# Four graph-attention layers on eight cores: the third layer's row is spread by DMA instead of by TensorE transposes

### What is the reference?

```python
h = relu(layernorm(x)); x = x + L0(h, adj)   # one head, leaky ReLU 0.1, softmax over neighbours, ELU
h = relu(layernorm(x)); x = x + L1(h, adj)   # 8 heads of q.k attention under the mask, relu, Wo
h = relu(layernorm(x)); x = x + L2(h, adj)
h = relu(layernorm(x)); x = x + L3(h, adj)   # 8 heads of q.k attention, gated with x
# x: 16 graphs x 512 nodes x 256, adj: 16 x 512 x 512

def L2(x, adj):                              # the third layer, which the change touches
    h = (x @ W).reshape(b, n, 8, 32)
    s_i = einsum('bnhd,hd->bnh', h, a[:, :32])
    s_j = einsum('bnhd,hd->bnh', h, a[:, 32:])
    e = leaky_relu(s_i[:, :, None] + s_j[:, None], 0.2)
    alpha = softmax(where(adj, e, -inf), axis=2)
    return elu(einsum('bijh,bjhd->bihd', alpha, h).reshape(b, n, 256))
```

### What was edited?

The four transposes of a `bc` step are gone; SyncE issues one DMA per head that reads the head's row of `rows` from its one partition and writes it to all 128 partitions, into one of three places per graph that are free at that time (two halves of `hn`, one half of `ez`). The edge steps read that copy in SBUF instead of the score bank, and `bc` steps no longer take a turn in the score banks. The matmul of `rows` now yields 104 rows instead of 40: s_j, -s_i, and s_j again on 40 partitions, so that one maximum and one subtraction make both rows. The compare is of -s_i with s_j without the steep factor; the ScalarE form applies it in its scale. The table of steps, the movers, the edge letters (from `daadddda`, `ddaddada` to `ddaddadd` twice) and the shifts by engine are all new.

```diff
-EDGES = {4: "daadddda", 5: "ddaddada"}
+EDGES = {4: "ddaddadd", 5: "ddaddadd"}
...
-SCORE_BANKS = users("sc", "bc", "ga")
+SCORE_BANKS = users("sc", "ga")
...
+        spread = [[z[:, 0:2, :], z[:, 2:4, :], e[:, 2:4, :]] for z, e in zip(hn, ez)]
...
+                if kind == "bc":
+                    h = step[2]
+                    sp.wait_ge(S["rows_ready"], done("rows_ready", ("rows", v)))
+                    sp.wait_ge(S["ht_made"], done("ht_made", ("ht", v, 1)))
+                    if h >= 3:
+                        last = ("bc", v, h - 3)
+                        event = "ramp_ready" if ramps(last) else "edges_ready"
+                        sp.wait_ge(S[event], done(event, last))
+                    row = rows[g][32 + h:33 + h, :].rearrange("p (o n) -> p o n", o=1).broadcast_to([1, P, N])
+                    sp.dma_start(spread[g][h % 3], row)\
+                        .then_inc(spread_by_dma[g][h % 3], 16)
...
-                    act.wait_ge(S["bc_made"], done("bc_made", step))
+                    act.wait_ge(S["cols_ready"], done("cols_ready", ("cols", v)))
+                    act.wait_ge(spread_by_dma[g][h % 3], 16 * (h // 3 + 1))
                     for t in range(NT):
-                        ins = sc.activation(dst[:, t, :], pscore[turn(step, SCORE_BANKS) % 3][:, :], ACT.Relu,
-                                            scale=-1.0, bias=steep_sj[g][:, t, h:h + 1])
+                        ins = sc.activation(dst[:, t, :], spread[g][h % 3], ACT.Relu,
+                                            scale=-STEEP, bias=steep_sj[g][:, t, h:h + 1])
...
-                    vec.tensor_reduce(top[0:8, 12:13], bank[0:8, :], axis=AX_X, op=ALU.max)
-                    vec.tensor_reduce(top[32:40, 12:13], bank[0:8, :], axis=AX_X, op=ALU.max).then_inc(link_dve, 1)
+                    vec.tensor_reduce(top[0:40, 12:13], bank[64:104, :], axis=AX_X, op=ALU.max).then_inc(link_dve, 1)
                     dve.wait_ge(link_dve, w.next_link())
-                    vec.tensor_scalar(rows[g][0:8, :], bank[0:8, :], top[0:8, 12:13], None,
-                                      op0=ALU.subtract).then_inc(link_dve, 1)
-                    dve.wait_ge(link_dve, w.next_link())
-                    vec.tensor_scalar(rows[g][32:40, :], bank[32:40, :], top[32:40, 12:13], None,
-                                      op0=ALU.add).then_inc(S["rows_ready"], 1)
+                    vec.tensor_scalar(rows[g][0:40, :], bank[0:40, :], top[0:40, 12:13], None,
+                                      op0=ALU.subtract).then_inc(S["rows_ready"], 1)
...
-                        dve.wait_ge(S["bc_made"], done("bc_made", step))
-                        row = pscore[turn(step, SCORE_BANKS) % 3]
+                        dve.wait_ge(S["cols_ready"], done("cols_ready", ("cols", v)))
+                        dve.wait_ge(spread_by_dma[g][h % 3], 16 * (h // 3 + 1))
                         for t in range(NT):
-                            ins = vec.scalar_tensor_tensor(out=dst[:, t, :], in0=row[:, :],
-                                                           scalar=steep_sj[g][:, t, h:h + 1],
+                            ins = vec.scalar_tensor_tensor(out=dst[:, t, :], in0=spread[g][h % 3],
+                                                           scalar=edge_sj[g][:, t, h:h + 1],
                                                            in1=edge_t[g][:, t, :], op0=ALU.is_lt, op1=ALU.mult)
...
-                        last = mm(bank[0:40, :], wa[:, c, :], hts[:, c, :], start=c == 0, stop=c == DC - 1)
+                        last = mm(bank[0:104, :], wa[:, c, :], hts[:, c, :], start=c == 0, stop=c == DC - 1)
...
-                if kind == "bc":
-                    h = step[2]
-                    pe.wait_ge(S["cols_ready"], done("cols_ready", ("cols", v)))
-                    dst = score_bank(step)
-                    for t in range(NT):
-                        last = nc.tensor.transpose(dst[:, P * t:P * t + P],
-                                                   steep_si[g][:, t, h:h + 1].broadcast_to([P, P]), ident[:, :])
-                    last.then_inc(S["bc_made"], 1)
```

More of the change, by code:

```diff
@@ L65 @@
 TABLE = """
[L66 to L95, removed]
@@ L96 @@
-tr:7.15 sc:7.21 sc:7.22 tr:7.16 tr:7.17 sc:7.23 sc:7.24 sc:7.25 tr:7.18 tr:7.19 gate:6.1 tr:7.20 tr:7.21 sc:7.26
-sc:7.27 pv:7.1 sc:7.28 tr:7.22 tr:7.23 no:7.0 tr:7.24 tr:7.25 sc:7.29 sc:7.30 sc:7.31 tr:7.26 tr:7.27 ga:7.0 ri:7.1
-tr:7.28 tr:7.29 rb:7.1 cn:7.0 pv:7.2 tr:7.30 pv:7.3 tr:7.31 no:7.1 ga:7.1 cn:7.1 gate:7.0 gate:7.1
+w0:0 ht:0.0 stats:0 ht:0.1 v0:0.0 v0:0.1 s2:0 mask:0 norm:0 v0:0.2 ht:1.0 ht:1.1 stats:1 e:0.0 e:0.1 v0:0.3 lk:0.0
+norm:1 v0:1.0 mask:1 e:0.2 v0:1.1 tr:0.0 v0:1.2 tr:0.1 s2:1 e:0.3 pv0:0.0 e:1.0 tr:0.2 e:1.1 e:1.2 lk:1.0 pv0:0.1
@@ new lines @@
+elu:0.0 pv0:0.2 bias:0 tr:0.3 elu2:0.0 pv0:0.3 elu:0.1 tr:1.0 elu2:0.1 stats:2 v0:1.3 tr:1.1 pv0:1.0 tr:1.2 pv0:1.1
+pv0:1.2 ht:2.0 ht:2.1 e:1.3 qk:2.0.0 norm:2 qk:2.0.1 elu:1.0 tr:1.3 vp:2.0 pv0:1.3 ad:0 elu:1.1 elu2:1.0 vp:2.1 wa:0
+sc:2.0 sc:2.1 sc:2.2 sc:2.3 elu2:1.1 lk:0.1 tr:2.0 sc:2.4 sc:2.5 tr:2.1 stats:3 tr:2.2 qk:2.1.0 sc:2.6 tr:2.3 tr:2.4
+sc:2.7 sc:2.8 sc:2.9 tr:2.5 qk:2.1.1 sc:2.10 tr:2.6 tr:2.7 sc:2.11 sc:2.12 maskt:0.0 sc:2.13 pv:2.0 tr:2.8 tr:2.9
+norm:3 sc:2.14 tr:2.10 sc:2.15 tr:2.11 sc:2.16 tr:2.12 sc:2.17 sc:2.18 tr:2.13 tr:2.14 ht:3.0 sc:2.19 ht:3.1 sc:2.20
@@ new lines @@
+sc:2.21 tr:2.15 ri:2.0 tr:2.16 sc:2.22 qk:3.0.0 sc:2.23 tr:2.17 tr:2.18 sc:2.24 qk:3.0.1 rb:2.0 tr:2.19 sc:2.25
+sc:2.26 pv:2.1 tr:2.20 sc:2.27 tr:2.21 tr:2.22 tr:2.23 no:2.0 sc:2.28 sc:2.29 tr:2.24 tr:2.25 sc:2.30 sc:2.31 pv:2.2
+sc:3.0 tr:2.26 tr:2.27 ri:2.1 tr:2.28 sc:3.1 tr:2.29 sc:3.2 rb:2.1 tr:2.30 tr:2.31 sc:3.3 sc:3.4 pv:2.3 sc:3.5
+no:2.1 tr:3.0 sc:3.6 sc:3.7 tr:3.1 sc:3.8 y:2.0 y:2.1 stats:4 sc:3.9 tr:3.2 qk:3.1.0 tr:3.3 qk:3.1.1 tr:3.4 tr:3.5
+norm:4 sc:3.10 sc:3.11 ht:4.0 tr:3.6 ht:4.1 rows:4 sc:3.12 vp:4.0 sc:3.13 sc:3.14 cols:4 tr:3.7 vp:4.1 xp:4 sc:3.15
@@ new lines @@
+tr:3.8 sc:3.16 xa:4.0 tr:3.9 xa:4.1 vp:3.0 xa:4.2 xa:4.3 vp:3.1 xb:4.0 xb:4.1 pv:3.0 tr:3.10 xb:4.2 maskt:0.1 lk:1.1
+xb:4.3 tr:3.11 tr:3.12 sc:3.17 maskt:1.0 sc:3.18 tr:3.13 sc:3.19 tr:3.14 sc:3.20 tr:3.15 tr:3.16 ms:4.0 bc:4.0
+bc:4.1 bc:4.2 ms:4.1 ms:4.2 ms:4.3 bc:4.3 bc:4.4 pc:4.0 pc:4.1 tr:3.17 bc:4.5 pc:4.2 bc:4.6 sc:3.21 bc:4.7 pc:4.3
+sc:3.22 pc:4.4 sc:3.23 pc:4.5 sc:3.24 tr:3.18 ri:3.0 tr:3.19 pc:4.6 sc:3.25 tr:3.20 sc:3.26 pc:4.7 sc:3.27 sc:3.28
+tr:3.21 z2:4 sc:3.29 tr:3.22 tr:3.23 elu:4.0 pv:3.1 elu:4.1 elu2:4.0 elu2:4.1 tr:3.24 tr:3.25 rb:3.0 stats:6 tr:3.26
@@ new lines @@
+no:3.0 tr:3.27 sc:3.30 pv:3.2 sc:3.31 tr:3.28 tr:3.29 norm:6 tr:3.30 ri:3.1 ht:6.0 ht:6.1 tr:3.31 qk:6.0.0 qk:6.0.1
+pv:3.3 rb:3.1 no:3.1 y:3.0 sc:6.0 sc:6.1 y:3.1 stats:5 sc:6.2 sc:6.3 tr:6.0 norm:5 vp:6.0 vp:6.1 tr:6.1 sc:6.4
+sc:6.5 sc:6.6 ht:5.0 tr:6.2 ht:5.1 rows:5 sc:6.7 vp:5.0 tr:6.3 sc:6.8 sc:6.9 cols:5 vp:5.1 xp:5 sc:6.10 qk:6.1.0
+xa:5.0 xa:5.1 tr:6.4 xa:5.2 qk:6.1.1 xa:5.3 xb:5.0 tr:6.5 xb:5.1 tr:6.6 xb:5.2 tr:6.7 xb:5.3 tr:6.8 sc:6.11
+maskt:1.1 pv:6.0 tr:6.9 sc:6.12 sc:6.13 sc:6.14 tr:6.10 sc:6.15 sc:6.16 bc:5.0 tr:6.11 sc:6.17 ms:5.0 tr:6.12 ms:5.1
@@ new lines @@
+bc:5.1 ms:5.2 bc:5.2 bc:5.3 ms:5.3 pc:5.0 pc:5.1 bc:5.4 bc:5.5 tr:6.13 pc:5.2 bc:5.6 pc:5.3 bc:5.7 sc:6.18 sc:6.19
+tr:6.14 pc:5.4 pc:5.5 tr:6.15 pc:5.6 sc:6.20 sc:6.21 ri:6.0 sc:6.22 tr:6.16 pc:5.7 sc:6.23 tr:6.17 z2:5 sc:6.24
+tr:6.18 sc:6.25 tr:6.19 elu:5.0 elu:5.1 pv:6.1 tr:6.20 elu2:5.0 elu2:5.1 tr:6.21 tr:6.22 stats:7 tr:6.23 sc:6.26
+tr:6.24 sc:6.27 tr:6.25 norm:7 rb:6.0 sc:6.28 sc:6.29 tr:6.26 sc:6.30 ht:7.0 ht:7.1 tr:6.27 sc:6.31 no:6.0 qk:7.0.0
+qk:7.0.1 lk:0.2 pv:6.2 tr:6.28 vp:7.0 vp:7.1 tr:6.29 sc:7.0 sc:7.1 cn:6.0 sc:7.2 tr:6.30 tr:6.31 ri:6.1 sc:7.3
@@ new lines @@
+qk:7.1.0 sc:7.4 tr:7.0 tr:7.1 sc:7.5 sc:7.6 qk:7.1.1 tr:7.2 tr:7.3 sc:7.7 sc:7.8 sc:7.9 rb:6.1 tr:7.4 sc:7.10 pv:6.3
+tr:7.5 sc:7.11 no:6.1 tr:7.6 tr:7.7 sc:7.12 sc:7.13 cn:6.1 sc:7.14 tr:7.8 tr:7.9 gate:6.0 tr:7.10 sc:7.15 tr:7.11
+sc:7.16 sc:7.17 pv:7.0 tr:7.12 tr:7.13 sc:7.18 tr:7.14 sc:7.19 tr:7.15 sc:7.20 sc:7.21 tr:7.16 pv:7.1 sc:7.22
+tr:7.17 sc:7.23 sc:7.24 sc:7.25 ri:7.0 tr:7.18 sc:7.26 tr:7.19 gate:6.1 lk:0.3 tr:7.20 tr:7.21 rb:7.0 sc:7.27
+tr:7.22 no:7.0 tr:7.23 sc:7.28 sc:7.29 tr:7.24 tr:7.25 cn:7.0 sc:7.30 sc:7.31 ga:7.0 tr:7.26 tr:7.27 tr:7.28 tr:7.29
@@ L99 @@
+ri:7.1 lk:1.2 rb:7.1 pv:7.2 tr:7.30 pv:7.3 tr:7.31 no:7.1 ga:7.1 lk:1.3 cn:7.1 gate:7.0 gate:7.1
 """
@@ L109 @@
 MOVERS = {
[L110 to L115, removed]
+    0: "aaad",
+    1: "adad",
+    2: "aaaaadaaaaadaaddddaaadaaaaddaaad",
+    3: "ddaaaaddaadaaaaadaaaaaaaaaaaaadd",
+    6: "aaadaadaaaadaaaaaaaaaaaaaadddaad",
+    7: "aaaaaddadadaadaadaadaaaaaaddaada",
 }
-EDGES = {4: "daadddda", 5: "ddaddada"}
+EDGES = {4: "ddaddadd", 5: "ddaddadd"}
 LEAKS = {0: "addd", 1: "addd"}
 DELAY = {
[16 rows of a table removed]
[15 rows of a table added]
 }
@@ L153 @@
     "xb": {"xmid_ready": "act", "xlo_ready": "pool"}, "ms": {"ms_made": "pe", "ms_ready": "act"},
```

(29 more changed lines are left out.)

### Where does the old version spend its time?

How to read it: one execution, slowest core, us unless ns; L and a number is a source line. 1 busy time by engine, 2 the same in 40 slices (tenths; PEclk the granted TensorE clock), 3 DMA queues, 4 the chain that set the end, 5 groups by cost and what they waited for, 6 DMA issues and landing times.

```text
span 318.1 us, 7504 instructions; the slowest of 8 cores (316.3 to 318.1 us)
## 1 busy us (share of the span) xinstructions
PE 294.5 (93%) x2678; PEld 224.5 (71%) x2678; DVE 250.7 (79%) x626; ACT 226.3 (71%) x535; POOL 61.0 (19%) x112
## 2 busy tenths in 40 slices
PE   6899787999999999899989899999996999999993
PEld 6478656577677677799855677579875667878772
DVE  2788947999986978899995589888979659965734
ACT  1278343999988689946787178993898869897721
POOL 1200100230000105537700011535851000000000
PEclk9799999999999999999999999999999999999998
DMA  6990004435350091000000720035000080910001
GB/s 158 287 301 17 0 1 108 93 83 117 70 130 4 14 189 64 2 2 4 3 2 0 152 48 3 0 83 120 2 2 3 7 190 3 198 35 3 33 2 66
DMA packets 14890, 20.68 MB, mean 65 GB/s; under 512 B 2307, under 2 KB 7686, under 8 KB 14854
## 3 DMA queue, kind: packets, MB, share of 16 engines
q1 hardware_dynamic: 14854, 20.20, 26.2%
HBM read 6.56 MB, written 1.05 MB: 24 GB/s over the span
## 4 chain that ended last, share of the span: by engine, by line
PE 77%; ACT 7%; DVE 5%; POOL 4%; issue 3%; DMA 2%; SPq 1%; POOLq 0%; DVEq 0%; ACTq 0%
PE ptrans L1085 15%; PE pmisc L1048 9%; PE pscore L1078 8%; PE pout L1112 8%; PE pmisc L1040 7%; PE pmisc L1093 5%; PE ptrans L1182 5%; PE pmisc L1163 4%; ACT probs L696 3%; PE pmisc L1154 2%; PE pmisc L1011 2%; PE pmisc L1022 2%; PE pscore L1154 2%; PE pscore L1171 2%; PE pmisc L1126 2%
## 5 line engine op out<-in xcount | busy, mean ns | idle before, releaser
L696 ACT ACTIVATE probs<-probs,shift 128x512 f32<-128x512 f32 x128 | 91.5, 718 | 10.3 <-DVE shift L832 10.1
L832 DVE CUSTOM_DVE_ANT_0 probs<-pscore,mask 128x512 f32<-128x512 f32 x128 | 84.0, 686 | 15.5 <-issue 10.5
L1085 PE MATMUL ptrans<-ident,probs 128*128 128x128 f32 x544 | 78.4, 275 | 7.2 <-ACT probs_t L705 4.7
L1085 PEld LDWEIGHTS ptrans<-ident,probs 128*128 128x128 f32 x544 | 63.2, 141 | 26.8 <-ACT probs L696 10.1
L705 ACT ACTIVATE probs_t<-ptrans 128x512 f32<-128x512 f32 x94 | 54.2, 594 | 11.0 <-PE ptrans L1085 10.0
L1078 PE MATMUL pscore<-stack 96*128 96x512 f32 x128 | 53.1, 466 | 0.8 <-DMA stack<-split 0.4
L530 POOL TENSOR_TENSOR rstd<-vare,power 128x4 f32<-128x4 f32 x8 | 8.1, 1014 | 128.2 <-DVE vare L777 128.2
L1112 PE MATMUL pout<-probs_t,val 128*32 128x256 f32 x512 | 30.7, 382 | 0.0
L902 DVE SCALAR_TENSOR_TENSOR edges<-pscore,steep_sj,edge_t 128x512 bf16<-128x512 f32 x40 | 27.0, 742 | 1.5 <-PE pscore L1171 1.0
L1078 PEld LDWEIGHTS pscore<-stack 96*128 96x128 f32 x128 | 22.2, 190 | 6.3 <-issue 3.1
L1182 PE MATMUL ptrans<-part,edges 128*128 128x66 bf16 x768 | 25.7, 193 | 0.4 <-ACT part L662 0.4
(11 more groups left out here) (139 smaller groups left out, 480.3 us busy)
## 6 DMA issues: line engine op xcount, KB each, us to landing
stack<-split SPq DMA_DIRECT2D x96, 128.0 KB, 2.4
probs_t<-in_adj SPq DMA_DIRECT2D x2, 1024.0 KB, 11.8
x<-in_x SPq DMA_DIRECT2D x4, 256.0 KB, 4.9
result<-hn SPq DMA_DIRECT2D x4, 256.0 KB, 2.2
w_v<-in_wv SPq DMA_DIRECT2D x2, 256.0 KB, 8.5
w_qk<-in_wg SPq DMA_DIRECT2D x1, 512.0 KB, 4.2
ot<-in_w0t SPq DMA_DIRECT2D x1, 256.0 KB, 4.4
w_s<-in_w SPq DMA_DIRECT2D x1, 256.0 KB, 5.4
```

The source lines that it names most:

```text
L696: sc.activation(buf[:, :], buf[:, :], ACT.Exp, scale=-1.0, bias=shift[g][:, step[2]:step[2] + 1], accum_out=sums[g][:, b, t, head:head + 1 ...
L832: vec.tensor_tensor_reduce(out=probs[turn(step, SCORES) % RING][:, :], in0=pscore[turn(step, SCORE_BANKS) % 3][:, :], in1=mask[g][:, t, :] ...
L1085: last = nc.tensor.transpose(dst[:, P * c:P * c + P], src[:, P * c:P * c + P], ident[:, :])
```

### How long did it take before?

| what | value |
|---|---|
| time, median of 3 runs | 321.16 us |
| profiled execution: its own time / its span | 319.95 / 318.1 us |
| spans of the 8 cores | 316.3 to 318.1 us |
| granted TensorE clock of the 8 cores | 0.990 to 0.997 |
| TensorE (PE) busy | 294.5 us, 93% |
| VectorE (DVE) / ScalarE (ACT) busy | 250.7 us, 79% / 226.3 us, 71% |
| GpSimd (POOL) busy | 61.0 us, 19% |
| DMA queue of the transfers, share of 16 engines | 26.2% |
| chain that ended last, by engine | PE 77%, ACT 7%, DVE 5%, POOL 4%, issue 3%, DMA 2% |

### Did it help?

New time over old: 1.328, so slower.

The changed kernel takes 426.4 us (425.35 to 427.35, 4 runs) where the kernel before takes 320.97 us in the same session: 1.328 of its time, with a 95% interval of 1.325 to 1.332. It is slower by 105 us; 314.8 us was predicted.

The account below looks back on a forecast made before the run. The prediction took TensorE to bound the kernel where the change acts, busy for 93% of the span. From 321.2 us it took 7.4 us of transposes and added 1 us for waits and order: 314.8 us, range 310.0 to 319.0 us.

Parts of the forecast that it names:

- The transfer that spreads a row lands in 4.9 us, as a load of 256 KB of the input x does: The added 256 KB DMA per head was priced at 4.9 us landing, like 256 KB of x, and expected just hidden.
- the sign of the forecast: For the whole kernel: faster by over 0.3%, given a chance of 0.87.
- Three places for spread rows let a head come every 2.6 us, about as often as now: In the edge steps, three buffers over (4.9 + 4 x 0.74) us were to make a head every 2.6 us.
- The 2.75 us that a head was said to take in the kernel before: Pace of the heads before the change, against which the 2.6 us per head with transfers was set.
- The way to the other side: Spread lands like a weight load, 8.5 us; a head every 3.8 us, TensorE waits, 331 us; slower had 0.08.
- Sixteen heads' transposes are 7.4 us of TensorE that leave the kernel: In the chain of waits, four transposes per head at 0.46 us, sixteen heads: 7.4 us taken off the time.
- the same price: The forecast's price for a head's four transposes on TensorE: 0.46 us.
- VectorE stays about level, ScalarE loses 5.5 us: In row and edge passes, VectorE loses about 3 us and gains 3.5 us; ScalarE gives up two heads, 5.5 us.
- The new order of steps and what waits remain cost 1 us: Allowance for waits on the spread transfers and the other order of steps: 1 us added to the time.

### Why was the prediction wrong?

**The main cause.** Each head's row is read 128 times from one partition, and such reads move only 28.9 GB/s with the 16 DMA engines busy for 80% or more, so that one head's 256 KB take 9.07 us, where the kernel before started a head every 2.44 us. The 16 heads then run at the pace of the transfers. With the same transfers reading 128 partitions in place of one, and nothing else changed, they landed in 2.6 us instead of 23.8 us and the kernel took 330.5 us instead of 426.4 us: 96 of the 105 us.

What limits the read is shared by neighbouring partitions. With each transfer cut into four that read partitions 32 to 35 the kernel took 430.1 us; with partitions 20, 24, 28 and 32 it took 340.2 us. The Trainium skill, page SBUF - State Buffer, section on the DMA port swizzle, says that the 128 partitions lie behind 16 ports for DMA, eight partitions each, that 0 to 3 and 32 to 35 share one, and that a port carries about 27 GB/s. This case agrees: 28.9 GB/s from one partition, a little above that figure, no faster from four of that group (430.1 us), and fast from four that lie in four groups (340.2 us).

Point by point:

- *The transfer that spreads a row lands in 4.9 us, as a load of 256 KB of the input x does.* This step failed, and the sign of the forecast with it. The size was matched, and the number of partitions that are read was not: the loads come from HBM, the 128 KB stack transfers read 32 partitions. The spread's landing measured 23.8 us.
- *Three places for spread rows let a head come every 2.6 us, about as often as now.* This took the landing for a latency that three transfers share. They stand in line, so three in flight land no faster than one after the other: 9.07 us apart in the mean. The 2.75 us that a head was said to take in the kernel before is not what its trace shows either: there eight heads start 2.44 us apart.
- *The way to the other side: one partition read 128 times lands late, 8.5 us, for 331 us.* The mechanism was the right one, and a slower kernel got a chance of 8%. The price was far too low: 8.5 us was taken as a landing and divided by three places, while a head costs 9.07 us undivided.
- *Sixteen heads' transposes are 7.4 us of TensorE that leave the kernel.* They leave, but the time does not follow. In the kernel before, with one transpose of four per head, 48 of the 64 transposes went, 5.4 us at the same price; TensorE's busy time fell by 3.0 us (mean of the eight cores) and the time by 1.1 us (0.9963, 0.9942 to 0.9984). A TensorE that shows busy for 20 of 20 us did not set the pace alone: once the transposes were cut, its share of the chain fell from 77% to 68%, and GpSimd's went from 4% to 7%, with 45% between 200 and 235 us, where the second graph's heads are made.
- *VectorE stays about level, ScalarE loses 5.5 us.* By count, yes (VectorE's busy time went from 250.7 to 254.8 us, ScalarE's from 226.3 to 222.2 us); by length of a pass, no. The row moved from PSUM to SBUF, so both tensors of the compare lie in SBUF, and then VectorE and GpSimd slow each other. In the kernel before, with nothing changed but that the compare reads its row from SBUF, the compare went from 742 to 849 ns, GpSimd's four passes per head from 1.89 to 2.37 us, and the kernel from 320.3 to 328.4 us. That 8 us is of the size of the 9.8 us that remain with fast transfers. In the changed kernel itself the compare is 774 ns in the mean; that the two engines seldom meet when both wait for transfers is the likely reason, not a shown one.
- *The new order of steps and what waits remain cost 1 us.* With transfers from 128 partitions the new order took 330.5 us and the old one 338.3 us; it is worth 8 us with such transfers, and was not at fault.

The Trainium skill, page SBUF - State Buffer, section on who interferes with whom, states that a VectorE instruction with two SBUF inputs contends with a GpSimd instruction that reads SBUF, and that one with at most one SBUF input, outside the perf modes that use two ports, does not. The trace agrees on both: with transfers from 128 partitions the same GpSimd pass takes 0.69 us beside the compare and 0.45 us beside VectorE's work on the scores, which come from PSUM.

Left open: the parts were measured in different kernels and don't add up to a sum (the slower compare in the old order, the transposes without the DMA), so the 9.8 us that remain with fast transfers are not divided between GpSimd, waits for transfers and the order. Nor is it shown why whole transfers stand in line. Heads 0 to 3 read partitions 32 to 35 and heads 4 to 7 read 36 to 39, outside that group, and yet head 4, issued before head 3 had landed, came 8.0 and 9.6 us after it in the two graphs, like the others; the order of the queue may hold it back as well as the source.

### What carries over to other kernels?

Price a DMA by the partitions that it reads, not by its bytes alone: one row spread to 128 partitions is a read of one partition 128 times, and here reading its neighbours as well did not help, while reading partitions four apart did. Take a landing time from a transfer with the same kind of source; where several are in flight, ask whether they stand in line before the landing is divided by their number. And an operand that moves from PSUM to SBUF changes more than its own pass: look at what GpSimd does at that time.

### What did the runs show that was not expected?

- The 16 DMA engines show as 80% busy or more at 27 to 34 GB/s, and as busy at 324 GB/s: here a busy DMA share says little of the bandwidth in use.
- Four 64 KB transfers from four neighbouring partitions landed in 11.0 us, from partitions four apart in 3.8 us.
- VectorE's compare and GpSimd's passes, side by side, fall into step: eight compares in 6.59 us are 0.82 us each, and GpSimd's passes start 0.81 to 0.83 us apart (142.11, 142.92, 143.75 us). In the kernel before, where the compare reads PSUM, it is 0.74 us and the first of those passes 0.41 us; one after the other they would need 1.15 us, so here neither waits for the whole recorded length of the other. Beside VectorE's pass over edges in bf16 (148.71 us, 1.35 us long, both inputs in SBUF) it is different: a GpSimd pass that begins at 149.05 us takes 1.28 us, where its mean in the kernel before is 0.43 us, and ends 0.27 us after it.
- TensorE's granted clock was 0.67 between 143 and 170 us and 0.61 between 170 and 196 us, where it was busy for 14.56 of 27 and 12.68 of 26 us, and 1.00 again between 210 and 245 us; the first two are means of its levels of 1.2 and 2.4 GHz (0.50 and 1.00). Matmuls on the edges took 235 ns in the mean instead of 193 ns in the kernel before; their line is not among those that the page lists of the chain that ended last, so little hung on it.
